# A graph kernel's two gather stages: TensorE's signals moved from the last matmul of a group to a drain behind it

### Which function is being tuned?

```python
# layer 0
msg  = _mlp(concat([x[row], edge_attr]), W1, b1, g1, be1)   # linear, batch norm over edges, silu
agg  = segment_sum(msg, col) / maximum(count, 1)
x    = layernorm(x + _mlp(concat([x, agg]), W2, b2, g2, be2))
# layer 1
agg  = segment_sum(relu(x[src] + edge_attr), dst)
x    = layernorm(x + relu(((1 + eps) * x + agg) @ W.T + b))
```

### Which lines change?

In four places the semaphore increment leaves the last matmul of a group. A `drain` on TensorE's queue, put right behind the group, carries it: an instruction that is over when everything that the engine was given before it is over. What waits for these semaphores, and for which values, stays as it was, and so does the order of all matmuls. There are 4 x 625 = 2,500 more instructions on TensorE, two in each slot of either stage, and none is taken away. Stage B and the node updates keep their signals on matmuls.

```diff
@@ stage A, turn_rows
                         for j in range(TG):
-                            last = nc.tensor.transpose(banks(2 * (s % 2), 2, P, EG)[:, j * P:(j + 1) * P],
+                            nc.tensor.transpose(banks(2 * (s % 2), 2, P, EG)[:, j * P:(j + 1) * P],
                                                        Z[:, r, j, :], ident[:, :])
-                        last.then_inc(rows_done, 1)
+                        pe.drain().then_inc(rows_done, 1)
@@ stage A, dense
                         for j in range(TG):
-                            last = nc.tensor.matmul(PS[0:D, bank + ab, HC:HC + WIN], ones_bf[:, :],
+                            nc.tensor.matmul(PS[0:D, bank + ab, HC:HC + WIN], ones_bf[:, :],
                                                     hot[:, q % 5, ab, j, :], start=(j == 0), stop=(j == TG - 1))
-                        last.then_inc(dense_done, 1)
+                        pe.drain().then_inc(dense_done, 1)
@@ stage C, edge_sum
                         nc.tensor.matmul(PS[:, s % SUMS, 0:HC], ident[:, :], X[:, r, :, :].rearrange("p t c -> p (t c)"),
-                                         start=False, stop=True).then_inc(sum_put, 1)
+                                         start=False, stop=True)
+                        pe.drain().then_inc(sum_put, 1)
@@ stage C, segment_sum
                         for j in range(TG):
-                            last = nc.tensor.matmul(PS[D:P, SUMS + s % SUMS, 0:WIN], msg[:, s % RING, j, :], hot[:, s % RING, j, :],
+                            nc.tensor.matmul(PS[D:P, SUMS + s % SUMS, 0:WIN], msg[:, s % RING, j, :], hot[:, s % RING, j, :],
                                                     start=(j == 0), stop=(j == TG - 1))
-                        last.then_inc(summed, 1)
+                        pe.drain().then_inc(summed, 1)
```

### What does the profiler show before the change?

How to read it: one execution, slowest core, us unless ns; L and a number is a source line. 1 busy time by engine, 2 the same in 40 slices (tenths; PEclk the granted TensorE clock), 3 DMA queues, 4 the chain that set the end, 5 groups by cost and what they waited for, 6 DMA issues and landing times. The chain is left out here.

```text
span 10066.2 us, 84087 instructions
## 1 busy us (share of the span) xinstructions
PE 4527.2 (45%) x22658; PEld 2801.9 (28%) x22658; DVE 1862.4 (19%) x4868; ACT 1240.6 (12%) x2056; POOL 5978.4 (59%) x6272
## 2 busy tenths in 40 slices
PE   3443433433344334347984444444444444444445
PEld 1222222222222222225872222222222222222222
DVE  2111111111111111116763000000000000000002
ACT  0100000000000000004664000000000000000001
POOL 6666666666666666661003666666666666666663
PEclk7666666666666666668995666666666666666666
DMA  3222222222222222224551212212211122112121
GB/s 78 69 67 67 69 67 67 67 66 69 67 67 69 67 67 68 66 70 125 169 156 51 46 45 46 46 45 45 47 45 45 45 47 46 45 46 46 45 46 33
DMA packets 800215, 638.45 MB, mean 63 GB/s; under 512 B 532451, under 2 KB 618703, under 8 KB 799368
## 3 DMA queue, kind: packets, MB, share of 16 engines
q1 hardware_dynamic: 553308, 326.50, 12.1%
q0 software_dynamic: 200416, 208.55, 10.9%
q10 hardware_dynamic: 46400, 102.52, 3.1%
HBM read 528.15 MB, written 108.90 MB: 63 GB/s over the span
## 5 line engine op out<-in xcount | busy, mean ns | idle before, releaser
L371 POOL DMA_INDIRECT Z<-in_x_dram,src_idx x3125 | 2973.6, 952 | 1604.4 <-issue 894.8
L1198 POOL DMA_INDIRECT X<-x_scratch,src_idx x3125 | 2974.6, 952 | 1600.7 <-issue 908.1
L416 PE MATMUL PS<-ZT,W_sb 128*64 128x320 f32 x2500 | 1191.3, 618 | 2728.2 <-ACT ZT L456 2362.5
L1220 PE MATMUL PS<-hot_c,msg_c 128*64 128x48 f32 x6250 | 818.8, 251 | 1980.9 <-issue 1978.2
L1220 PEld LDWEIGHTS PS<-hot_c,msg_c 128*64 128x64 f32 x6250 | 641.9, 166 | 2412.9 <-issue 2313.2
L416 PEld LDWEIGHTS PS<-ZT,W_sb 128*64 128x64 f32 x2500 | 394.3, 184 | 3163.6 <-issue 2143.2
L522 DVE BATCH_NORM_STATS2 stats<-PS 128x320 f32 (+1 forms) x624 | 279.4, 490 | 3674.0 <-remote 3403.9
L456 ACT ACTIVATE ZT<-PS 128x640 f32<-128x640 f32 x625 | 428.2, 703 | 4150.5 <-remote 3430.7
L1257 DVE TENSOR_TENSOR table<-table,PS 64x48 f32 x625 | 130.3, 208 | 4018.0 <-DMA shares_scratch<-counts 2847.1
L1209 PE MATMUL PS<-E,ident 128*128 128x320 f32 x1250 | 682.2, 616 | 292.4 <-issue 279.6
L1240 ACT ACTIVATE msg_c<-PS 128x320 f32<-128x320 f32 x625 | 258.3, 437 | 4270.7 <-DMA counts_scratch<-table 2398.3
(11 more groups left out here) (135 smaller groups left out, 2487.3 us busy)
## 6 DMA issues: line engine op xcount, KB each, us to landing
Z<-in_edge_attr_dram SPq DMA_DIRECT2D x625, 160.0 KB
E<-in_edge_attr_dram SPq DMA_DIRECT2D x625, 160.0 KB
h_scratch<-h_ring ACTq DMA_DIRECT2D x312, 320.0 KB
hT<-h_scratch SPq DMA_DIRECT2D x312, 320.0 KB
Z<-in_x_dram,src_idx POOLq DMA_INDIRECT x3125
X<-x_scratch,src_idx POOLq DMA_INDIRECT x3125
x_nodes<-in_x_dram SPq DMA_DIRECT2D x1, 3125.0 KB
x_ring<-in_x_dram SPq DMA_DIRECT2D x25, 125.0 KB
```

What stands on the lines that cost most here:

```text
L371: nc.gpsimd.indirect_dma_start(out=Z[:, r, j, 0:D], out_offset=None, in_=x, in_offset=bass.IndirectOffsetOnAxis(ap=src_idx[:, n:n + 1], ax ...
L416: nc.tensor.matmul(PS[ab * D:(ab + 1) * D, bank + c, 0:HC], W1_sb[:, :], ZT[:, s % 2, c * HC:(c + 1) * HC], start=True, stop=True)
L1198: nc.gpsimd.indirect_dma_start(out=X[:, r, j, :], out_offset=None, in_=x1_dram, in_offset=bass.IndirectOffsetOnAxis(ap=src_idx[:, n:n + 1] ...
L1220: last = nc.tensor.matmul(PS[D:P, SUMS + s % SUMS, 0:WIN], msg[:, s % RING, j, :], hot[:, s % RING, j, :], start=(j == 0), stop=(j == TG - 1))
```

### How long did it take before?

| | |
|---|---|
| median of three executions | 10,061.75 us (10,055.24 to 10,064.97) |
| the profiled execution | 10,067.99 us, its span 10,066.2 us |
| mean granted TensorE clock | 0.657 of full speed |
| GpSimd busy | 5,978.4 us, 59% of the span |
| TensorE busy, matmuls | 4,527.2 us, 45% |
| VectorE, ScalarE busy | 1,862.4 us and 1,240.6 us |
| memory traffic | 63 GB/s over the span |

### What did the forecast say?

GpSimd's gathers, with waits for TensorE's late-acknowledged slots, were taken as the bound. Profiled 10,068 + 210 (stage A) + 275 (stage C) = 10,553 us, predicted as 10,550 us; range 9,850 to 10,950 us.

### Faster or slower?

Change in run time: +5.0%.

| | before | after |
|---|---|---|
| median | 10,063.3 us (10,055.2 to 10,068.7, 8 executions) | 10,570.5 us (10,542.4 to 10,583.1, 8 executions) |
| ratio | 1 | 1.0503 [1.0491, 1.0514] |
| profiled execution, span | 10,066.2 us | 10,533.2 us |
| mean granted TensorE clock | 0.657 | 0.608 |

The two spans differ by 467 us, the medians by 507. From the first and last gathers of either stage, the 467 us lie here: stage A's gathers took 123.5 us more (4,681.2 for 4,557.6), stage C's 326.2 us more (4,826.9 for 4,500.7), all the rest 17 us.

A forecast was written before the change was run, and what follows sets the result against it.

The forecast's parts named there:

- 1.4 and 0.5: Slots assumed with drains: 1.4 passed in stage A's prompt window (1 to 1.8), 0.5 more in stage C's bunch (0 to 1).
- What bounds it: Both stages: GpSimd's gathers, 6.26 us a slot, plus about one microsecond waiting for TensorE to finish the slot ten back.
- Late acknowledgements, signals included: TensorE during gathers: finished instructions acknowledged slowly, in order, signals 6 to 25 us late; some 60 matmuls recorded ahead.
- Bare price of a drain: TensorE, both stages: 0.2 us a drain, 0.4 us a slot; a quiet slot goes from 1.99 to 2.4 us.
- Stage A, +210 us: Stage A: stalls every 3.0 slots instead of 4, 7.63 us a slot, +210 us (+50 to +425).
- 4.1 us a stall beyond the usual gap: Stage A: GpSimd's stall time per period beyond its normal gap between gathers, used unchanged for the kernel with drains.
- Stage C, +275 us: Stage C: stalls every 3.6 slots instead of 6, 7.64 us a slot against 7.20, +275 us (+125 to +510).
- Waits of GpSimd: Both stages: GpSimd's waits for TensorE grow from 1,308 us to about 1,800 us.
- round the late path: Rival, chance 0.30: the sequencer sends the drain's signal before late acknowledgements; around 9,900 us (0.18) or far below (0.12).
- Nothing: Rival, chance 0.08: drains hide, both stages keep periods of four and six slots, 10,050 to 10,080 us.
- Slower still: Rival, both stages: drains acknowledged at the slow pace too, 0.15 us a slot, +190 us; no chance of its own.
- 457 us: TensorE: about 183 ns exposed by each of 2,500 drains if all lay on the path; not taken into the sum.

The follow-up runs named there:

- the kernel with unmoved signals: Changed kernel with the four drains kept but the increments left on the last matmuls: 10,441.0 us, 1.0425 times the kernel before.
- the two plain kernels: Changed kernel with stage C's indexed gathers replaced by five plain blocks a slot, issued by SyncE or by GpSimd (other output): 7,608 and 7,422 us.
- fewer instructions: Kernel before, without drains, some TensorE work moved to VectorE, 10 weight-load and matmul pairs a slot instead of 14: 10,068.9 us, 0.9994.

### Why was the prediction right, and where its steps were off?

The forecast was 10,550 us, the result 10,570.5. The sign and the mechanism in outline held: a drain waits for the late completion, and TensorE's run-ahead goes. That the time came out within 20 us is luck. Stage A was put 86 us too high and stage C 51 us too low, and both rest on values (1.4 and 0.5) chosen inside wide bounds.

- **What bounds it.** GpSimd's ring, freed late by TensorE: right. The change moved nothing else that counts (17 us outside the gathers).
- **Late acknowledgements, signals included.** An inference then; drains of up to 28 us and the kernel with unmoved signals show now that completions are late and the signals with them. Whether it is only the acknowledgement or the execution that is late stays open. That indexed gathers cause it is shown by the two plain kernels. That TensorE is throttled to a pace *per instruction* is only half borne out: with fewer instructions the stalls came further apart, but there was no gain.
- **Bare price of a drain**, taken as 0.2 us, too little. In the quiet stretch, at a granted clock of 1.00 before and after, a slot went from 1.99 to 2.62 us, where 2.4 was forecast: 0.31 us a drain. It lies beside GpSimd's 6.26 us and is not in the sum.
- **Stage A, +210 us; it was +124.** The period was nearly right: three slots in 177 of 216 intervals, four before in 146 of 162. The term that failed is the "4.1 us a stall beyond the usual gap", kept constant. By the table's count it was 3.88 us before and 3.41 us after; over 217 stalls these 0.47 us are 102 us. Of the 170 stalls over 3 us, 62 now end with the transposes' drain, and these are the short ones (3.55 us).
- **Stage C, +275 us; it was +326.** The forecast was 5.0 us beyond the gap every 3.6 slots, 1.39 us a slot. The trace has 193 stalls, one in 3.2 slots (87 intervals of three, 81 of four, 24 of one), of 4.55 us beyond the gap: 1.41 us a slot. Each term was off by a tenth, and the two cancelled. What was mis-sized is the slot's own time, gathers and usual gaps: 6.32 us and not 6.26, some 38 of the missing 51 us (it was 6.28 before). More gathers last over 1 us there, 201 for 84. The base was mixed too: the same sum gives 7.09 us for the kernel before (6.26 + 5.0/6), and against that it would have been +347 us, but I set it against the 7.20 us read. Inside the stalls something did change that I had not in the sum: of those over 3 us the mean rose from 4.97 to 5.63 us, since the edge sum now often starts only after the release. I had named what is queued behind a drain, but didn't ask for whom it is urgent.
- **Waits of GpSimd**: about 1,800 us forecast, 1,716.5 read, with more stalls over 3 us (170 for 151 in stage A, 149 for 114 in stage C). The median gather stayed at 0.95 us, as forecast; the fast stretches went, as forecast.
- **Rival "round the late path"** (0.30): fell. A drain's signal comes with the matmuls' completion, 0.05 us behind their own signal and not ahead of it. **"Nothing"**: fell, N did shrink. **"Slower still"**, drains acknowledged at the slow pace: fell, a second one takes 13 ns and the kernel with 2,500 more of them is not slower.

The Trainium skill, page "TensorE: Matmul & The Clock Gate", section "Part 2: What happens when you issue a matmul", says that a lone matmul pays for its way through the array. The estimate worked out from it in the prediction, 457 us, comes near the 507 us by coincidence: in the runs the price depends on which group stands behind the drain, 137 against 466 us for the same number of drains.

### What carries over to other kernels?

A drain's own price is small (13 ns if nothing is under way, 0.3 us where the queue is busy); what it cost here was decided mostly by the group that stood behind it, and by who waited for that. Where completions are late for an outside reason, a drain is dearest ahead of the group whose signal frees the bounding engine's buffers (466 us); behind that group it cost 137 us, which is still not nothing. Another order of the groups was not tried. And a total that comes out right can hide terms that don't: here stage A's stall was too long in the sum, stage C's two terms cancelled each other, and then the stages did.

### What did the hardware show that I had not expected?

- Indexed gathers issued by GpSimd hold up the completion of TensorE's instructions, by up to 27.7 us in the changed kernel; plain transfers of the same size and number of packets, issued by GpSimd at 2.9 times the rate, don't (longest drain 2.5 us). What in the gather does it is open.
- With 14 or 10 pairs of weight load and matmul a slot on TensorE, GpSimd's slot comes out the same, 7.29 and 7.26 us in stage A, 7.20 and 7.24 us in stage C (where VectorE frees the ring in the second case), with stalls every four and five, and every five to six and eight slots.
- A memset of 0.12 us behind a gather costs GpSimd no time: the gap before the next gather shrinks from 0.30 to 0.19 us.
- The matmul's own signal and the end of a drain behind it come within 0.1 us of each other, even where both are many us behind the recorded end.
- With a second drain the kernel was 75 us faster, and the same file gave 1.0306 on one chip and 1.0426 on another, though the kernel before differs by 0.5% between them. Differences of this size can be compared only beside each other on one chip.
